# Differential attention's output with lane-wise sums, ScalarE's order in the slot loop, and the third route inside batch norm and softmax

## The chip, the cores and the metric

One NeuronCore of a Trainium2 chip runs the whole program in one launch. Five engines work side by side and wait for one another on semaphores: PE (TensorE, matmuls and transposes), VectorE (DVE), ScalarE (ACT), GpSimd (POOL) and SyncE (SP, which here only issues DMAs). The metric is the device time of one execution in microseconds (us), as a median over runs.

## What is computed

Four layers, each of the form `x = x + attention(norm(x)) * silu(experts(norm(x)))`, on 2048 tokens of 128 features, in float32. The change touches the end of the attention of layer 2, the experts of layer 2 (soft slots) and the routing of layer 3:

```python
# layer 2, attention: two causal softmaxes per head, 16 heads of 8
attn = a1 - lam * a2
out = einsum('bhqk,bhkd->bhqd', attn, v)
rms = mean(out * out, axis=-1)                       # over the 8 values of a head
out = out * rsqrt(rms + 1e-6) * head_norm_w * (1 - LAMBDA_INIT)
return out @ Wo.T + bo
# layer 2, experts: 64 experts x 32 slots = 2048 logits for each token
logits = (x @ phi_w.T + phi_b)
D = softmax(logits over the 32 slots);  C = softmax(logits over the 64 experts)
X_tilde = einsum('tznp,tzd->npd', D, x)
...                                                  # experts on the slots: Y_tilde
Y = einsum('tznp,npH->tzH', C, Y_tilde)
# layer 3, attention: batch norm of q, k, v over all tokens, then causal softmax, two projections
xa = (xa - mean) * rsqrt(var + EPS) * gamma + beta
# layer 3, experts: one shared expert, and one of seven chosen for each token
idx = top_k(softmax(x @ Wg[:, :7]), 1)
```

## The kernel before

The activations lie with the 128 features on the partitions ("lanes") and the 2048 tokens along the free axis. Work is cut into four chunks of 512 tokens (`TURNS`, index `c`) or 16 blocks of 128 (`BLK`). Every stage is one `nc.Block()`: each engine has its own program in it, written by hand in the order in which it is to run, and all engines meet at a barrier at its end. Nothing schedules; what an engine does next is the next line of its program. `ins.then_inc(sem, 1)` raises a semaphore when an instruction ends, `engine.wait_ge(sem, n)` stops the engine until it stands at n. `core.ps` is PSUM with eight banks of 128 x 512 floats; `core.work`, `core.big_a` and `core.big_b` are large areas of SBUF that the stages share out anew.

The stages that matter here, in order:

- `differential_output` (the output stage). `rope[:, 0]` and `rope[:, 1]` hold the two unnormalised products, `rope[:, 2]` and `rope[:, 3]` rows from which the softmax sums are formed. PE forms the sums with 32 narrow matmuls (L2384) that put tokens on the partitions; VectorE inverts them (L2312) and multiplies lambda in; GpSimd spreads each head's number over its 8 columns (L2345); PE transposes that back to lanes (L2395), and VectorE scales from PSUM (L2323 to L2326). ScalarE squares (L2374), PE takes mean squares with narrow matmuls (L2404), ScalarE forms the inverse root with Ln and Exp, GpSimd spreads it again, PE transposes it (L2413), VectorE normalises (L2330), PE projects (L2420), ScalarE stores (L2369).
- `slots_in` (the slot loop) runs over 16 blocks n. PE forms 2048 logits of block n + 2 in four pieces (L2535), and ScalarE stores each piece (`store`, L2593). VectorE takes maxima over slots (L2648, "expert maxima") and over experts (L2654) and subtracts the first (L2658, `d1_ready`); ScalarE takes Exp (`exp_dispatch`, L2597); VectorE sums it (L2667) and inverts (L2669); GpSimd multiplies (L2698), and PE adds the block into the slots (`add_slots`, L2551). For the other softmax GpSimd subtracts the maxima (`shift`, L2692), ScalarE takes Exp (`exp_combine`, L2601), GpSimd adds the two halves of 1024 columns (the half sum, L2703, `half_ready`), VectorE reduces them (the half-slot reduction, L2678), and PE transposes the block (`turn`, L2544), which ScalarE stores (L2609) and SyncE spills.
- `route(core, 3)` (the third route): logits of eight experts (L911), tokens turned to rows (L916, four PSUM banks), and then VectorE alone: softmax, the maximum, gates, and a prefix count that gives each token its row in the slots. Every VectorE step waits for the one before it (`then`). In the middle PE counts (L921, L922).
- `batchnorm_attention`: LoRA products (L2870), 12 projections of 512 columns (L2878), which ScalarE copies (L2892) and VectorE takes statistics of (L2908); then aggregates and the final scale. GpSimd meanwhile sends 16 blocks of token rows to their slots in DRAM (`send_row`, L493).
- `causal_softmax`, eight rounds, in which VectorE takes maxima (L3053), weighs (L3068) and copies (L3061, L3075, L3079).
- `shared_expert` (L1336 to L1373), in which GpSimd and SyncE have nothing to do, and `gathered_experts`, which reads the rows that were sent.

## Time and profile before

| | us |
|---|---|
| median of 3 runs | 1551.79 (1550.33 to 1552.62) |
| the profiled execution, its own time | 1551.08 |
| its span, first to last instruction | 1549.3 |

| engine | busy us | share of the span |
|---|---|---|
| PE | 1177.5 | 76% |
| VectorE | 886.3 | 57% |
| GpSimd | 664.7 | 43% |
| ScalarE | 580.6 | 37% |

### The profile page before, as it was taken

The numbers are of one execution on the slowest core, as the hardware profiler recorded it, in microseconds if no ns is written. First come the engines' busy times: TensorE is split into PE (matmuls) and PEld (weight loads), VectorE is DVE, ScalarE is ACT, GpSimd is POOL, SyncE is SP. The second block draws the span as 40 slices with busy tenths as digits, with TensorE's granted clock in tenths as the row PEclk, the third lists the DMA queues.
The fourth block names the chain that finished last, engine by engine and source line by source line (L and its number), as shares of the span: only waits on it lengthen the run. The fifth ranks groups of instructions, "written<-read, shape, count | busy, mean of one in ns | idle before, by whom it ended". The sixth has DMA issues, their size and how long they took to land. (4 is left out here: it accounts for less than half of the span.)

```text
span 1549.3 us, 22310 instructions
## 1 busy us (share of the span) xinstructions
PE 1177.5 (76%) x8632; PEld 795.8 (51%) x8632; DVE 886.3 (57%) x1502; ACT 580.6 (37%) x1156; POOL 664.7 (43%) x639
## 2 busy tenths in 40 slices
PE   5135869986588688687999997798788669857864
PEld 3013647875365477643555555533333338635554
DVE  2775953333665311267778773379899849355222
ACT  3013113222277444242555554145556540225221
POOL 0016522332245166344555553158677828030162
PEclk8557999997689899898999998589899979968898
DMA  4901002002001255303000000001111238010242
GB/s 167 368 29 43 1 22 62 24 26 60 1 19 40 92 179 176 120 0 137 3 2 3 2 3 2 1 27 81 55 82 82 82 123 338 11 33 1 70 131 92
DMA packets 49580, 107.98 MB, mean 70 GB/s; under 512 B 6147, under 2 KB 35715, under 8 KB 44326
## 3 DMA queue, kind: packets, MB, share of 16 engines
q1 hardware_dynamic: 38838, 74.65, 13.5%
q0 software_dynamic: 10640, 31.93, 6.2%
q8 instruction: 69, 1.13, 0.3%
q14 instruction: 33, 0.27, 0.1%
HBM read 75.92 MB, written 40.32 MB: 75 GB/s over the span
## 5 line engine op out<-in xcount | busy, mean ns | idle before, releaser
L2190 DVE TENSOR_REDUCE work<-banks 128x3 f32<-128x384 f32 x256 | 124.6, 551 | 53.3 <-PE banks L2079 53.3
L493 POOL DMA_INDIRECT slots<-work,slot_of x80 | 78.9, 987 | 146.7 <-SPq L523 68.8
L2147 ACT ACTIVATE work<-banks 128x384 f32<-128x384 f32 x256 | 104.9, 495 | 98.3 <-PE banks L2102 98.3
L2235 POOL TENSOR_SCALAR_AFFINE_SELECT work<-work 128x512 f32<-128x512 f32 x128 | 78.6, 638 | 63.3 <-ACT work L2147 63.3
L1471 PE MATMUL banks<-work 128*128 128x256 f32 x296 | 75.4, 399 | 38.2 <-DMA work<-in_l_rows,work 38.2
L1559 POOL DMA_INDIRECT choice_out<-work x74 | 72.0, 973 | 42.5 <-DVE work L1535 21.3
L2692 POOL TENSOR_TENSOR work<-work 128x2048 f32<-128x2048 f32 x16 | 72.8, 4547 | 27.8 <-DVE work L2658 27.8
L1276 DVE TENSOR_TENSOR work<-work,banks 128x384 f32<-128x384 f32 x64 | 31.2, 488 | 89.2 <-PE banks L1211 77.0
L1471 PEld LDWEIGHTS banks<-work 128*128 128x128 f32 x296 | 55.4, 197 | 51.2 <-issue 26.7
L1288 POOL DMA_INDIRECT choice_out<-work x40 | 38.5, 963 | 94.3 <-DVE work L1268 84.6
L2535 PE MATMUL banks<-big_a,xn 128*128 128x512 f32 x128 | 76.4, 681 | 0.0
L2544 PE MATMUL banks<-const,work 128*128 128x128 f32 x256 | 41.3, 330 | 46.2 <-ACT work L2601 46.2
L2219 POOL TENSOR_TENSOR work<-big_b,const 128x256 f32<-128x256 f32 x64 | 42.7, 671 | 58.6 <-PE banks L2102 58.6
L2544 PEld LDWEIGHTS banks<-const,work 128*128 128x128 f32 x256 | 37.0, 173 | 59.4 <-ACT work L2601 59.4
L2065 PE MATMUL banks<-masked_bf,ident_bf 128*128 128x256 bf16 x256 | 55.2, 285 | 14.8 <-POOL work L2219 6.1
L2593 ACT ACTIVATE work<-banks 128x512 f32<-128x512 f32 x64 | 38.1, 597 | 75.3 <-PE banks L2535 75.2
L2698 POOL TENSOR_TENSOR work<-work 128x2048 f32<-128x2048 f32 x16 | 58.3, 3645 | 15.6 <-DVE work L2669 15.6
L1532 DVE TENSOR_TENSOR work<-banks,work 128x256 f32<-128x256 f32 x23 | 9.8, 425 | 94.7 <-PE banks L1479 94.7
L1833 DVE TENSOR_TENSOR work<-work,const 128x512 f32<-128x512 f32 x64 | 41.9, 697 | 34.5 <-ACT work L1779 34.5
L1779 ACT ACTIVATE work<-banks 128x384 f32<-128x384 f32 x128 | 53.3, 529 | 19.2 <-PE banks L1704 19.0
L1479 PEld LDWEIGHTS banks<-work 128*128 128x128 f32 x480 | 59.2, 192 | 2.0
L2551 PE MATMUL banks<-work,big_a 128*128 128x512 f32 x128 | 60.0, 613 | 0.0
(436 smaller groups left out, 3077.8 us busy)
## 6 DMA issues: line engine op xcount, KB each, us to landing
combine<-big_b SPq DMA_DIRECT2D x16, 1024.0 KB, 3.8
big_a<-combine SPq DMA_DIRECT2D x12, 1024.0 KB, 6.9
work<-choice_out SPq DMA_DIRECT2D x20, 256.0 KB, 4.3
work<-slots SPq DMA_DIRECT2D x37, 130.0 KB, 3.0
big_a<-in_expert_w SPq DMA_DIRECT2D x1, 4096.0 KB, 15.2
big_b<-combine SPq DMA_DIRECT2D x4, 1024.0 KB, 5.9
slots<-in_empty SPq DMA_DIRECT2D x1, 2990.0 KB, 28.6
slots<-in_empty SPq DMA_DIRECT2D x1, 2600.0 KB, 10.5
```

The lines of the kernel that those rows point to most:

```text
L493: return pool.indirect_dma_start(core.dram[f"slots{layer}"], bass.IndirectOffsetOnAxis(ap=core.slot_of[:, n:n + 1], axis=0), core.rows_sen ...
L1471: pe.matmul(pair(m)[:, h, :], lhsT=w1[:, m % RING, h, :], rhs=x_t[:, m % 2, :], start=True, stop=True).then_inc(in_ready, 1)
L1479: mm = pe.matmul(ps[:, OUT_BANK + m % 2, s * D:(s + 1) * D], lhsT=hid[:, m % 2, at:at + P], rhs=w2[:, m % RING, h, :], start=(h == 0 and s ...
L1559: pool.indirect_dma_start(choice_out, bass.IndirectOffsetOnAxis(ap=to, axis=0), y[:, m % LONG, s * D:(s + 1) * D], None).then_inc(y_sent[m ...
L2147: act.activation(pt[:, w % P_RING, g, :], ps[:, banks_of["turned", n], 0:W3], ACT.Exp).then_inc(exp_ready, 1)
L2190: dve.tensor_reduce(m[:, j, g, :], ps[:, banks_of["score", n], 0:W3].rearrange("p (a k) -> p a k", a=3), AX.X, ALU.max, negate=True).then_ ...
L2235: ins = pool.affine_select(a, a, [[0, GROUPS], [1, P]], ALU.is_ge, 0.0, base=0, channel_multiplier=-1)
L2535: pe.matmul(ps[:, bank, :], lhsT=core.xn[:, m * P:(m + 1) * P], rhs=phi[:, part(c)], start=False, stop=True).then_inc(logit_ready, 1)
L2544: mm = pe.transpose(ps[:, bank, b * P:(b + 1) * P], logit[:, n % RING, at:at + P], core.c("ident"))
L2551: mm = pe.matmul(ps[:, SLOT_BANK + c, :], lhsT=xt[:, n * P:(n + 1) * P], rhs=disp[:, n % 2, part(c)], start=(n == 0), stop=(n == BLK - 1), ...
L2692: pool.tensor_tensor(a, a, per_slot(m2[:, m % 2]), ALU.subtract).then_inc(d2_ready, 1)
L2698: pool.tensor_tensor(a, a, per_expert(r1[:, n % 2]), ALU.mult).then_inc(disp_ready, 1)
```

## The change

In `differential_output` the narrow sum matmuls and all transposes go. A matrix `sum_to_lanes`, which GpSimd fills at the start from the constant `sum_of_head`, makes one matmul of 512 columns deliver each head's sum on all 8 lanes of that head; the same holds for the mean squares, with the constant `headmean`. ScalarE inverts with Ln and Exp, lambda becomes one number for each lane (three small VectorE operations), the square moves from ScalarE to GpSimd, and each result has two PSUM banks. In `slots_in` ScalarE stores two logit pieces, takes `exp_combine`, and stores the other two, and GpSimd's half sum waits for one semaphore more. The body of `route` becomes a class `Route` whose VectorE program is a generator: each `yield` stands where an engine would wait for its own step, and `advance(steps, k)` emits the next k steps. Routes 0 and 1 run it at one go, with the same instructions as before. The third route's stage is gone: its PE and ScalarE parts stand at the head of batch norm (with two token banks instead of four), its 45 VectorE steps stand between the statistics, the aggregates and the first rounds of softmax. Softmax keeps its tiles in `big_a`, the route in `big_b`. The row sends move to `shared_expert`.

```diff
 def differential_output(core, rope):
 ...
         def _(dve):
 ...
+            dve.tensor_tensor(lam[:, 0:HEADS], lam[:, 0:HEADS], core.c("mean_of_head"), ALU.mult).then_inc(lam_spread, 1)
+            dve.wait_ge(lam_spread, 1)
+            dve.tensor_reduce(lam_of_lane, lam[:, 0:HEADS], AX.X, ALU.add).then_inc(lam_spread, 1)
+            dve.wait_ge(lam_spread, 2)
+            dve.tensor_scalar(lam_of_lane, lam_of_lane, float(HD), None, ALU.mult).then_inc(lam_spread, 1)
 ...
             def scale(c):
                 k = c % 2
-                dve.wait_ge(wide_turned, c + 1)
-                if c >= 2:
-                    dve.wait_ge(sq_ready, c - 1)
+                dve.wait_ge(inv_ready, c + 1)
                 first = o[:, c, :]
-                dve.tensor_tensor(first, rope[:, 0, chunk(c)], ps[:, FACTOR_BANK + 2 * k, :], ALU.mult)
-                dve.tensor_tensor(second[:, k, :], rope[:, 1, chunk(c)], ps[:, FACTOR_BANK + 2 * k + 1, :], ALU.mult).then_inc(scaled, 1)
+                dve.tensor_tensor(first, rope[:, 0, chunk(c)], inv[:, k, 0, :], ALU.mult)
+                dve.scalar_tensor_tensor(second[:, k, :], rope[:, 1, chunk(c)], lam_of_lane, inv[:, k, 1, :], ALU.mult,
+                                         ALU.mult).then_inc(scaled, 1)
 ...
         def _(pool):
-            pool.wait_ge(lam_applied, 1)
+            pool.tensor_copy(sum_to_lanes.rearrange("p (h d) -> p h d", d=HD),
+                             core.c("sum_of_head").unsqueeze(2).broadcast_to([P, HEADS, HD])).then_inc(spread_ready, 1)
             for c in range(TURNS):
+                pool.wait_ge(o_ready, c + 1)
                 if c >= 2:
 ...
+                    pool.wait_ge(ms_ready, c - 1)
+                pool.tensor_tensor(osq[:, c % 2, :], o[:, c, :], o[:, c, :], ALU.mult).then_inc(sq_ready, 1)
 ...
+            def invert(c):
+                k = c % 2
+                act.wait_ge(sums_ready, c + 1)
+                if c >= 2:
+                    act.wait_ge(scaled, c - 1)
+                act.activation(inv[:, k], ps[:, SUM_BANK + 2 * k:SUM_BANK + 2 * k + 2, :], ACT.Ln).then_inc(log_ready, 1)
+                act.wait_ge(log_ready, c + 1)
+                act.activation(inv[:, k], inv[:, k], ACT.Exp, scale=-1.0).then_inc(inv_ready, 1)
 ...
             for c in range(TURNS + 2):
                 if c < TURNS:
-                    act.wait_ge(o_ready, c + 1)
-                    act.activation(osq[:, c % 2, :], o[:, c, :], ACT.Square).then_inc(sq_ready, 1)
-                    root(c)
+                    invert(c)
+                if 1 <= c <= TURNS:
+                    root(c - 1)
                 if c >= 2:
                     store(c - 2)
 ...
+            def sums(c):
+                k = c % 2
+                if c >= 2:
+                    pe.wait_ge(log_ready, c - 1)
                 for s in range(2):
 ...
+                    mm = pe.matmul(ps[:, SUM_BANK + 2 * k + s, :], lhsT=sum_to_lanes, rhs=rope[:, 2 + s, chunk(c)], start=True, stop=True)
+                mm.then_inc(sums_ready, 1)
 ...
 def slots_in(core, phi, factor, slots):
 ...
             for n in range(BLK):
                 if n + 2 < BLK:
-                    store(n + 2)
+                    store(n + 2, range(NC // 2))
+                exp_combine(n)
+                if n + 2 < BLK:
+                    store(n + 2, range(NC // 2, NC))
                 if n % TB == 0 and n > 0:
                     widen(n // TB - 1)
-                exp_combine(n)
                 store_turned(n)
 ...
                 pool.wait_ge(e2_ready, n + 1)
+                if n + 1 < BLK:
+                    pool.wait_ge(d1_ready, n + 2)
                 if n >= 1:
                     pool.wait_ge(s2_ready, n)
 ...
+def advance(steps, count):
+
+    for _ in range(count):
+        next(steps, None)
 ...
+        def then(ins):
+
+            steps[0] += 1
+            now = steps[0]
+            ins.then_inc(step, 1)
+            yield
+            dve.wait_ge(step, now)
 ...
 def batchnorm_attention(core):
 ...
         def _(pe):
+            r.tensor_front(pe)
             pe.wait_ge(lora_loaded, 64)
 ...
+            r.tensor_count(pe, r.taken, 1)
 ...
         def _(act):
+            r.scalar_front(act)
 ...
         def _(dve):
+            steps.append(r.vector(dve))
             dve.wait_ge(core.loaded["w3"], 16)
+            advance(steps[0], 4)
             dve.wait_ge(delta_ready, 1)
 ...
                 dve.bn_stats(stats[:, n // TURNS, n % TURNS, :],
                              qkv[:, n // TURNS, n % TURNS * TW:(n % TURNS + 1) * TW]).then_inc(stats_ready, 1)
+                advance(steps[0], 2)
 ...
+            advance(steps[0], BN_TAIL)
             dve.wait_ge(sd_ready, 1)
 ...
-def causal_softmax(core, area, qkv, scale, shift, y, first, second):
+def causal_softmax(core, area, qkv, scale, shift, y, first, second, steps):
 ...
                     maxima(i + 2)
+                advance(steps, 2)
                 if 0 <= i + 1 < BATCH:
                     weigh(i + 1)
+                advance(steps, 1)
 ...
 def build(nc, dram):
 ...
-        route(core, 3)
         batchnorm_attention(core)
```

`BN_TAIL` is 9. PE in the output stage, before: L2384 are the sums, L2395 the transposes of the spread factors, L2404 the mean squares, L2413 the transposes of the spread roots.

```order
L2384 MATMUL banks<-const,big_b 128x16 x32
L2395 MATMUL banks<-const,work 128x128 x16
L2404 MATMUL banks<-const,work 128x16 x4
L2395 MATMUL banks<-const,work 128x128 x8
L2404 MATMUL banks<-const,work 128x16 x4
L2413 MATMUL banks<-const,work 128x128 x4
```

And after, for the same stage: L2454 are the sums, L2461 a mean square, L2467 a projection.

```order
L2454 MATMUL banks<-big_b,work 128x512 x4
L2461 MATMUL banks<-work,const 128x512
L2454 MATMUL banks<-big_b,work 128x512 x2
L2461 MATMUL banks<-work,const 128x512
L2467 MATMUL banks<-work,small 128x512
```

The sums of all tokens no longer stand ahead of everything; those of one chunk stand ahead of the mean square of the chunk before.

ScalarE at the start of the slot loop, before: L2597 is `exp_dispatch`, L2593 `store`, L2601 `exp_combine`, L2609 `store_turned`.

```order
L2584 ACTIVATE big_a<-banks 128x512 x3
L2597 ACTIVATE work<-work 128x2048
L2593 ACTIVATE work<-banks 128x512 x4
L2601 ACTIVATE work<-work 128x2048
L2609 ACTIVATE big_b<-banks 128x512 x4
```

And after (L2643, L2639, L2647 and L2655 are the same four in this order of naming):

```order
L2630 ACTIVATE big_a<-banks 128x512 x3
L2643 ACTIVATE work<-work 128x2048
L2639 ACTIVATE work<-banks 128x512 x2
L2647 ACTIVATE work<-work 128x2048
L2639 ACTIVATE work<-banks 128x512 x2
L2655 ACTIVATE big_b<-banks 128x512 x4
```

`exp_combine` moved ahead of the third and fourth store.

VectorE in batch norm, before:

```order
L2904 TENSOR_TENSOR work<-small,banks 128x128 x3
L2905 TENSOR_TENSOR work<-small,banks 128x128
L2908 BN_STATS work<-work 128x6 x12
L2912 BN_AGGR work<-work 128x2 x3
L2914 TENSOR_TENSOR work<-work,small 128x3
```

And after, the first rows of the same stretch; the rows on `big_b` are steps of the route:

```order
L2954 TENSOR_TENSOR work<-small,banks 128x128 x3
L2955 TENSOR_TENSOR work<-small,banks 128x128
L2958 BN_STATS work<-work 128x6
L1046 TENSOR_REDUCE big_b<-big_b 128x16
L1047 RECIPROCAL big_b<-big_b 128x16
L2958 BN_STATS work<-work 128x6
L1048 TENSOR_TENSOR big_b<-big_b 128x112
L976 TENSOR_REDUCE big_b<-big_b 128x16
```

Two steps of the route now stand behind each of the 12 statistics.

## Rows read from the trace of the kernel before

**Rows 1.** Busy us (and instructions) of each engine, clock, DMA, by stage

```profile
core 0: us, PE busy (x) PEld busy (x) DVE busy (x) ACT busy (x) POOL busy (x), PEclk, DMA share, GB/s
958.70:1004.70 46.00, 36.22 (x152) 30.39 (x152) 16.38 (x27) 7.10 (x17) 7.47 (x12) 0.57 0.01 1
1004.70:1249.80 245.10, 196.36 (x608) 90.58 (x608) 211.46 (x104) 137.32 (x172) 176.14 (x48) 0.91 0.17 69
...
1349.40:1372.10 22.70, 11.53 (x52) 10.88 (x52) 12.06 (x56) 2.48 (x5) 0.00 (x0) 0.58 0.00 1
...
1431.10:1455.60 24.50, 23.43 (x96) 14.20 (x96) 8.28 (x12) 6.06 (x9) 0.00 (x0) 0.93 0.00 1
```

**Rows 2.** Timeline: start us, us, engine line op; end of the output stage

```profile
1003.81 0.69 ACT L2369 ACTIVATE s<-banks,small 128x512 f32<-128x512 f32 x1 [1.28 <-PE banks L2420]
```

**Rows 3.** Groups by line and form: busy us, mean ns, idle before

```profile
L2326 DVE TENSOR_TENSOR work<-work 128x512 f32<-128x512 f32 x4 | 2.8, 693 | 0.1
...
L1942 POOL TENSOR_TENSOR work<-work,const 128x512 f32<-128x512 f32 x16 | 20.3, 1270 | 40.5 <-ACT work L1934 40.5
...
L2593 ACT ACTIVATE work<-banks 128x512 f32<-128x512 f32 x64 | 38.1, 597 | 75.3 <-PE banks L2535 75.2
...
L2597 ACT ACTIVATE work<-work 128x2048 f32<-128x2048 f32 x16 | 30.8, 1924 | 0.9 <-DVE work L2658 0.9
```

**Rows 4.** Columns as rows 1: L2878's matmuls at the lower, then the higher clock

```profile
1379.30:1382.80 3.50, 3.43 (x4) 1.51 (x5) 0.70 (x2) 0.60 (x1) 2.79 (x3) 0.50 0.17 57
1383.00:1392.00 9.00, 9.00 (x21) 3.71 (x19) 6.40 (x10) 5.97 (x10) 6.87 (x8) 0.97 0.16 52
```

**Rows 5.** Groups by line and form, slot loop, VectorE's two waits

```profile
L2667 DVE TENSOR_REDUCE work<-work 128x64 f32<-128x2048 f32 x16 | 36.4, 2274 | 6.2 <-ACT work L2597 6.2
...
L2678 DVE TENSOR_REDUCE work<-work 128x32 f32<-128x1024 f32 x16 | 31.5, 1966 | 14.1 <-POOL work L2703 13.6
```

**Rows 6.** Timeline of the slot loop: half sums and reductions

```profile
1034.13 4.42 POOL L2703 TENSOR_TENSOR work<-work 128x1024 f32<-128x1024 f32 x1
...
1135.61 2.27 DVE L2648 TENSOR_REDUCE work<-work 128x64 f32<-128x2048 f32 x1
...
1135.92 2.38 POOL L2703 TENSOR_TENSOR work<-work 128x1024 f32<-128x1024 f32 x1 [2.38 <-ACT work L2601]
...
1233.72 1.91 DVE L2678 TENSOR_REDUCE work<-work 128x32 f32<-128x1024 f32 x1 [2.25 <-POOL work L2703]
...
1244.47 1.89 DVE L2678 TENSOR_REDUCE work<-work 128x32 f32<-128x1024 f32 x1 [6.06 <-POOL work L2703]
```

**Rows 7.** Timeline of the third route

```profile
1349.45 6.93 PE L911 MATMUL banks<-small,xn 128*128 128x8 f32 x32 [3.60 <-PEq L206]
...
1356.23 3.64 PE L916 MATMUL banks<-const,xn 128*128 128x128 f32 x16
1356.42 0.29 DVE L1032 COPY work<-banks 128x128 f32<-128x128 f32 x1 [8.54 <-PE banks L911]
...
1364.14 0.27 DVE L982 COPY work<-banks 128x120 f32<-128x120 f32 x1 [1.22 <-issue]
...
1371.44 0.18 DVE L1023 CAST weights_of<-work 128x14 uint32<-128x14 f32 x1
```

**Rows 8.** Timeline of batch norm: LoRA, projections, first statistics, last step

```profile
1376.16 1.65 PE L2870 MATMUL banks<-work 64*128 64x128 f32 x6 [12.08 <-DMA work<-in_lora_proj_b]
...
1379.37 12.66 PE L2878 MATMUL banks<-xn,work 128*128 128x512 f32 x24 [1.14 <-DVE work L2905]
...
1382.12 0.69 DVE L2908 BATCH_NORM_STATS2 work<-work 128x6 f32<-128x512 f32 x1 [2.79 <-ACT work L2892]
...
1394.84 0.16 DVE L2918 TENSOR_TENSOR work<-small,work 128x3 f32<-128x3 f32 x1
```

**Rows 9.** Timeline of softmax, third round's maxima

```profile
1405.59 0.62 DVE L3053 TENSOR_REDUCE work<-banks 128x1 f32<-128x128 f32 x2 [1.92 <-PE banks L2999]
```

**Rows 10.** Last row send in batch norm (timeline); landing of all 80 (L493)

```profile
1391.85 0.96 POOL L493 DMA_INDIRECT slots<-work,slot_of  x1 [0.30 <-issue]
...
DMA to landing us min/median/max: 2.3/2.3/2.6
```

More of the change, by code:

```diff
@@ L865, in route @@
 def route(core, layer):
     nc, ps = core.nc, core.ps
-    name = f"route{layer}"
-    area = Area(core)
-    T = lambda: area.take(E, BLK)
-    V = lambda: area.take(BLK)
-    logit, prob, sel1, sel2, t1, t2, gate = (T() for _ in range(7))
-    m, s, r, p1, p2, w1, w2, q = (V() for _ in range(8))
-    lead = core.c("first").rearrange("p (e b) -> p e b", e=E)
-    logits_ready, step, shifted, exped, count_ready, counted, e2 = (
-        core.sem(f"{name}_{n}") for n in ("logits", "step", "shifted", "exp", "count", "counted", "exp2"))
@@ L892, in route @@
-    part, ends = area.take(E), area.take(E)
-    part_int = area.take(E).bitcast(I32)
-    base, taken, other = area.take(E, BLK), area.take(E, BLK), area.take(E, BLK)
-    ends_too = area.take(E)
-    slot = area.take(CHOICES, BLK)
-    if layer != 0:
-        NT, EXPERTS = TILES[layer], E if layer == 1 else E - 1
-        passed, expert_of = area.take(NT, EXPERTS), area.take(NT)
+    r = Route(core, layer, Area(core).take, {"logits": 0, "tokens": (5, 6, 7, 1), "rounds": 2, "before": ps[:, 3, 0:P], "in_block": ps[:, 4, 0:P]})
@@ L1025, in _ @@
-            logits = ps[:, 0, 0:P].rearrange("p (b e) -> p e b", e=E)
-            n = E if layer != 3 else E - 1
-            dve.wait_ge(logits_ready, 1)
-            if layer == 1:
-                dve.wait_ge(core.loaded["rows"], 16 * ROWS)
-                then(dve.tensor_tensor(logit, logits, core.row(3 * P, E * BLK).rearrange("p (e b) -> p e b", e=E), ALU.add))
-            else:
-                then(dve.tensor_copy(logit, logits))
-            then(dve.tensor_reduce(m, over(logit[:, 0:n, :]), AX.X, ALU.max))
@@ L1351, in _ @@
                 output(c)
+        @block.gpsimd
+        def _(pool):
+            pool.wait_ge(core.loaded["slots3"], 16)
+            for n in range(BLK):
+                send_row(pool, core, 3, n).then_inc(rows_in_slots, 16)
+            pool.wait_ge(rows_in_slots, 16 * BLK)
         @block.scalar
@@ L3091, in _ @@
                     store_s((i - 4) // 2)
+            for _ in steps:
+                pass
 def store(core):
```

592 lines of the change are left out of this document (305 added, 287 removed).

## Prediction

> **What bounds the kernel now.** The program is one chain of stages closed by barriers, so a stage is worth what its own last wait is worth. I first cut the span at the barriers [rows 1]: the output stage of differential attention (46.0 us), the loop over soft slots (245.1), the third route (22.7) and the shared expert (24.5) are where the edit works; batch norm and softmax lie between the last two. The rest of the span runs the same instructions in the same order. Then I read each stage in the order of time.
>
> The output stage is a serial chain: it opens at 958.7 and its last store ends at 1004.5 [rows 2], while VectorE is busy for 16.4 of 46.0 us, ScalarE for 7.1 and GpSimd for 7.5 [rows 1]. No engine is full; the handing on is the cost. The slot loop is the opposite: VectorE is busy for 211 of 245 us [rows 1], and what it loses is read from what ended its idle time: 6.2 us in front of L2667 waiting for ScalarE's exponential, 14.1 us in front of L2678 waiting for GpSimd's half sum [rows 5]. Of the 14.1, the last two blocks hold 2.25 and 6.06 [rows 6], which belong to the emptying pipeline. So 6.2 + 14.1 - 8.3 = 12.0 us can be had inside the loop. In the third route VectorE walks 45 short steps, one behind the other, with GpSimd idle and PE done after 11.5 of 22.7 us [rows 1].
>
> **The output stage.** Out go 32 narrow sum matmuls, the reciprocal, GpSimd's spreading copies and all transposes; in come, for each of four chunks, two matmuls of 512 columns, Ln and Exp over 1024 columns, three VectorE operations, a square on GpSimd, one matmul, Ln and Exp over 512, a scaling, the projection and the store. A matmul of 512 columns took 3.43/2 = 1.72 us at the lower clock (0.50 granted) and 9.0/10.5 = 0.86 at the higher (two instructions each) [rows 4]. The 1024-column ScalarE pass has no row; 0.60 for 512 and 1.92 for 2048 bound it [rows 3], and the line between them gives 1.04. VectorE is 0.69, the square 1.27 [rows 3]. The copy that spreads the sum matrix is under 1.27 and over nothing; I take 0.5. The three lambda operations added on VectorE touch 16 columns and run while PE and ScalarE do chunk 0; were that cover gone they would cost well under 1 us. First chunk: 0.5 + 2 x 1.72 + 2 x 1.04 + 3 x 0.69 + 1.27 + 1.3 (between the clocks) + 2 x 0.60 + 0.69 + 1.3 + 0.60 = 14.4, plus an estimated 1.2 for eight handovers: done at 974.3. The other three follow at a pace between ScalarE's own 2 x 1.04 + 3 x 0.60 = 3.9 us and PE's 4 x 1.72 = 6.9 at the lower clock. I take 5.6, nearer to the PE end, since PE issues in order and waits for each square before the next sums. End: 974.3 + 16.8 = 991.1 against 1004.5, a gain of **13**; the ends of the pace give 18 and 9.
>
> Against this speaks a row: GpSimd's half sum of 1024 columns took 4.42 us beside VectorE's two-input subtraction and 2.38 beside a reduction [rows 6]. The new scaling reads both inputs from SBUF, where one came from PSUM, and the square reads SBUF too; a square that becomes ready while the next chunk is scaled may thus be held by up to 3 x 0.69 = 2.1 us. The Trainium skill, "SBUF — State Buffer", section "Who interferes with whom", states it as an exclusive lock: a VectorE operation with two SBUF inputs and a GpSimd operation that reads SBUF block one another, and the one issued second waits for the whole of the first. The trace agrees in the half sum, whose 2.04 us of stretch is nearly that whole subtraction. If all squares but the last are held in full, the stage loses 3 x 1.3 to 3 x 2.1, about 4 us more of the gain; this is a rival below.
>
> **The slot loop.** ScalarE's order becomes two logit stores, Exp of the combine block, two stores, instead of four stores and then Exp. Before, one period could close as a ring: Exp, PE's transposes, slot sums, four logit pieces, the last store, Exp again. The Exp of 1.92 us [rows 3] now runs beside the last two pieces, so the ring has slack and VectorE's own work sets the period. Queued behind the earlier Exp are two stores; VectorE needs them only at its next expert maxima, which come after three long operations, so they are covered. The widening of every fourth block also moves behind Exp. GpSimd's half sum gets a new wait, for the subtraction of block n+1; behind it stand the next shift and, through it, the next Exp on ScalarE. It costs nothing where the half sum was late anyway (released by ScalarE at 1135.92, while L2648 had begun at 1135.61) [rows 6]. Elsewhere it starts about 0.1 us after the subtraction ends and lasts 2.38 against 2.27 of the reduction beside it [rows 6], so VectorE waits some 0.2 us a period: 15 x 0.2 = 3.0. I leave 1.5 for periods in which PE's clock falls. Gain 12.0 - 3.0 - 1.5 = **7.5**; the ends are 0 (the waits were the clock's doing) and 10.5 (a wait of 0.1 only, no such period).
>
> **The third route.** Its stage goes. Its PE part stands at the head of batch norm: logits end at 1349.45 + 6.93, the transposes add 3.64 [rows 7], and two token banks instead of four cost PE about 0.4. Then the LoRA products, 1379.37 - 1376.16 = 3.2 until the first projection [rows 8]: that starts at 1363.6 instead of 1379.37. The LoRA loads, issued at the same block's start, are hidden behind the logits. From the first projection the stage needed 15.6 us (to 1394.84 + 0.16) [rows 8]. Now VectorE does two route steps behind each of 12 statistics. The 45 steps ran from 1356.42 to 1371.62 with 1.22 us of waiting for the count [rows 7]: (15.2 - 1.2)/45 = 0.31 each. So: 2.75 to the first statistics (1382.12 - 1379.37); 12 x (0.69 + 2 x 0.31) = 15.7; 1.2 for the count, at which VectorE stops in the ninth round (on PE it stands behind all projections, and those are over by then); 0.5 for the aggregates, an estimate; nine tail steps, 2.8, of which a little lies under ScalarE's Ln and Exp, so 2.5; two steps, 0.6, at the end. Together 23.3: over at 1386.9 instead of 1395.0. The last 8 steps, 2.5 us, fall into the first three rounds of softmax, where VectorE waited up to 1.92 us for PE [rows 9]; I charge 0.4. Gain 8.1 - 0.4 = **7.7**; 5 if all eight steps and a longer count wait show, 10 if PE reaches the higher clock early. ScalarE's token copies are the same four, beside PE.
>
> **The sends.** The 16 row sends leave batch norm, where they were hidden, for the shared expert: 16 x (0.96 + 0.30) + 2.3 to land = 22.5 us [rows 10] under a stage of 24.5 [rows 1]. **Nothing**, or 1 us if the stage starts at the higher clock and shrinks below the sends. Routes 0 and 1 keep their instructions.
>
> **The sum.** 13 + 7.5 + 7.7 = 28.2. The profiled execution took 1551.08 us (its span 1549.3), 0.7 under the median of the runs: 1522.9, and 1523.6 as a median.
>
> **Rivals.** (1) Squares and scalings hold one another up in every chunk: +4, 1527.6. For it: the half sum's 4.42; against: ScalarE's inversion spaces the scalings. (2) PE stays at the lower clock through the output stage, as it did for the narrow work there (mean 0.57) [rows 1]: pace 6.9, 3 x 1.3 more, 1527.5. (3) The loop's waits came from the clock and not from ScalarE's order: 1531.1. For it: the slot loop had a mean grant of 0.91 [rows 1]. (4) The route's steps are not hidden and the sends stick out: 1523.6 + 3 + 1 = 1527.6. (5) The slower end: TensorE falls to the lower clock inside the slot loop, because it now waits elsewhere. A period's eight 512-column matmuls alone then take 8 x 0.86 = 6.9 us more, past VectorE's work; beyond 28.2/6.9, some 4 of 16 periods, the kernel is slower; at 7 periods it is 1523.6 + 48.3 = 1571.9. Against it: PE's wait in a period gets shorter. (6) PE reaches the higher clock at once in the output stage: pace 3.9, 3 x 1.7 less, 1518.5.
>
> **How the numbers follow.** Forecast 1523.6 (its own range 1516 to 1530): 0.50. Rivals 1, 2 and 4, around 1527.5, or two of them together, near 1531.5: 0.24. Rival 3: 0.10. Rival 6, also with the full 10.5 and 10 of the other parts, down to 1512: 0.09. Rival 5: 0.04. Most parts failing at once, within 0.2% of before (about 3 us, what a measurement of this kernel can tell from no change): 0.03. So faster by over 0.2% 0.93, within 0.2% 0.03, slower 0.04. The range 1512 to 1535 leaves out rival 5, the last case and the worst sums of low ends.
>
> **What the profile after would show.** Output stage 32 to 33 us long, its matmuls all 512 wide. In the loop, the idle time in front of the half-slot reduction about 0.2 us a period except at the end, and almost none behind the dispatch Exp; the half sum near 2.4 us everywhere. No stage between slots and batch norm; batch norm about 37 us, one VectorE stop of about 1.2 us in its ninth statistics. Shared expert 24 to 25 us, ended by VectorE and not by GpSimd. I am wrong if the two idle times in the loop stay above 8 us together (without the end), if the granted clock in it falls below 0.9, or if the output stage lasts over 38 us.

## The result and the profile after

The changed kernel took 1507.45 us (median of 4 runs, 1505.61 to 1511.90) against 1552.20 us (4 runs) for the kernel before: ratio 0.9716, 95% interval 0.9692 to 0.9740. The direction was as forecast, the size was not: 44.7 us were gained, 28.2 were forecast, and the time lies under the stated range of 1512 to 1535. Run again later beside other kernels, the change gave 1510.95 us (6 runs) against 1548.70 (11 runs), ratio 0.9738 (0.9705 to 0.9772), a gain of 37.8 us.

The profiled executions differ by 1549.3 - 1503.9 = 45.4 us. Cut at the first instruction of each stage, the difference falls as follows (us; "opening" is the slot loop from its first instruction to VectorE's first expert maxima, "loop" goes on to the last sum of experts):

| stage | before | after | gain | forecast |
|---|---|---|---|---|
| ahead of the output stage | 958.8 | 957.3 | 1.5 | 0 |
| output stage | 46.0 | 28.5 | 17.5 | 13 |
| slot loop, opening | 12.6 | 8.0 | 4.6 | 0 |
| slot loop, loop | 218.2 | 210.0 | 8.2 | 7.5 |
| end of the slot loop, norm, slot experts, slots out | 113.9 | 111.7 | 2.2 | 0 |
| third route and batch norm | 46.5 | 35.5 | 11.0 | 8.1 |
| softmax | 35.2 | 35.2 | 0.0 | -0.4 |
| shared expert | 24.5 | 24.5 | 0.0 | 0 |
| gathered experts, store | 93.7 | 93.3 | 0.4 | 0 |

In the kernel after, busy time by stage (columns as in [rows 1]) is this: output stage, opening, loop without its first ten us, batch norm with the route, softmax.

```profile
957.30:985.76 28.46, 20.61 (x32) 7.76 (x32) 13.99 (x28) 15.76 (x21) 4.87 (x5) 0.78 0.01 0
985.76:993.79 8.03, 6.85 (x18) 2.36 (x19) 0.00 (x0) 2.98 (x5) 0.00 (x0) 1.00 0.01 3
...
1004.01:1203.75 199.74, 166.98 (x532) 77.51 (x531) 191.86 (x93) 121.21 (x152) 157.58 (x46) 0.94 0.19 79
1315.44:1350.92 35.48, 26.67 (x84) 17.77 (x84) 17.76 (x68) 10.06 (x19) 0.00 (x0) 0.64 0.02 6
1350.92:1386.14 35.22, 28.67 (x128) 19.26 (x128) 21.87 (x78) 20.19 (x57) 0.00 (x0) 0.84 0.00 1
```

Against [rows 1], the output stage has 32 instead of 152 TensorE instructions, ScalarE's work has doubled to 15.8 us, and the granted clock has risen from 0.57 to 0.78. The timeline of the stage (start, us, engine, line) answers to [rows 2] and [rows 3]:

```profile
961.44 1.02 ACT L2423 ACTIVATE work<-banks 128x1024 f32<-128x1024 f32 x1 [2.09 <-PE banks L2454]
...
965.82 1.04 POOL L2411 TENSOR_TENSOR work<-work 128x512 f32<-128x512 f32 x1 [8.25 <-DVE work L2390]
966.20 1.20 DVE L2386 TENSOR_TENSOR work<-big_b,work 128x512 f32<-128x512 f32 x1 [0.47 <-ACT work L2425]
...
971.92 1.02 PE L2467 MATMUL banks<-work,small 128*128 128x512 f32 x2
...
974.44 0.67 ACT L2437 ACTIVATE s<-banks,small 128x512 f32<-128x512 f32 x1
...
975.57 1.48 POOL L2411 TENSOR_TENSOR work<-work 128x512 f32<-128x512 f32 x1 [5.66 <-DVE work L2390]
...
980.62 0.69 ACT L2437 ACTIVATE s<-banks,small 128x512 f32<-128x512 f32 x1
...
982.72 0.67 ACT L2437 ACTIVATE s<-banks,small 128x512 f32<-128x512 f32 x1
...
984.82 0.69 ACT L2437 ACTIVATE s<-banks,small 128x512 f32<-128x512 f32 x1 [1.43 <-PE banks L2467]
```

L2437 is the store of a chunk: the first begins 17.1 us after the opening, the last 10.4 us later. That is 3.5 us per chunk on average, but 6.2, 2.1 and 2.1 one by one. L2467 at 971.92 is the projection that the first store needs; it is over 1.5 us before that store begins. In the slot loop, the groups by line and form that answer to [rows 5], and below them from the timeline the last two half-slot reductions, that answer to [rows 6]:

```profile
L2715 DVE TENSOR_REDUCE work<-work 128x64 f32<-128x2048 f32 x16 | 36.3, 2268 | 0.0
L2726 DVE TENSOR_REDUCE work<-work 128x32 f32<-128x1024 f32 x16 | 31.0, 1937 | 13.3 <-POOL work L2753 13.3
```

```profile
1201.93 1.91 DVE L2726 TENSOR_REDUCE work<-work 128x32 f32<-128x1024 f32 x1 [2.54 <-POOL work L2753]
1212.69 1.92 DVE L2726 TENSOR_REDUCE work<-work 128x32 f32<-128x1024 f32 x1 [6.07 <-POOL work L2753]
```

The wait for ScalarE's exponential has gone from 6.2 to 0.0 us. The wait for the half sum is 13.3 - 2.54 - 6.07 = 4.7 us without the end, in 14 blocks of 0.34 each: it has changed from stops of 0.1 to 2.1 us, and none in the first four blocks, into a short one in every period.

The timeline of batch norm answers to [rows 7] and [rows 8]: first projection, first statistics, one later round (L2958 the statistics, L1051 and L1052 route steps), the wait for the count, the last step and softmax's first instruction.

```profile
1329.62 13.29 PE L2931 MATMUL banks<-xn,work 128*128 128x512 f32 x24 [1.06 <-DVE work L2955]
...
1332.36 0.69 DVE L2958 BATCH_NORM_STATS2 work<-work 128x6 f32<-128x512 f32 x1 [2.80 <-ACT work L2940]
...
1338.03 0.69 DVE L2958 BATCH_NORM_STATS2 work<-work 128x6 f32<-128x512 f32 x1
1338.63 0.26 DVE L1051 TENSOR_TENSOR big_b<-big_b 128x112 f32<-128x112 f32 x1
...
1338.93 0.34 DVE L1052 TENSOR_REDUCE big_b<-big_b 128x16 f32<-128x112 f32 x1
...
1339.19 0.68 DVE L2958 BATCH_NORM_STATS2 work<-work 128x6 f32<-128x512 f32 x1
...
1343.60 0.27 DVE L987 COPY big_b<-banks 128x120 f32<-128x120 f32 x1 [0.82 <-issue]
...
1350.45 0.16 DVE L2970 TENSOR_TENSOR work<-small,work 128x3 f32<-128x3 f32 x1
1350.92 2.22 ACT L3007 ACTIVATE big_a<-work 128x512 f32<-128x512 f32 x3 [2.38 <-PEq L2910]
```

The first projection starts 14.2 us after the stage's opening and the first statistics 2.74 us later, as worked out ahead. The round shown takes 1339.19 - 1338.03 = 1.16 us, where 0.69 + 2 x 0.31 = 1.31 had been charged: its first step starts 0.60 us after the statistics did, before their 0.69 are over, and the second 0.30 us behind the first. The stage is over sooner.

### The profile page after: what moved, and what is told of

Read it like the earlier page. It is cut to its first block and busy times, and to the rows that moved or that the text cites. A ratio compares the mean times of both kernels' runs of the same rounds, so it can differ in the third digit from the quotient of the medians.

```text
span 1503.9 us, 22057 instructions
## 1 busy us (share of the span) xinstructions
PE 1152.6 (77%) x8512; PEld 766.6 (51%) x8512; DVE 879.7 (58%) x1503; ACT 587.1 (39%) x1160; POOL 652.9 (43%) x632
## 5 line engine op out<-in xcount | busy, mean ns | idle before, releaser
L1537 PE MATMUL banks<-work 128*128 128x256 f32 x296 | 76.6, 404 | 38.3 <-DMA work<-in_l_rows,work 37.8
L1625 POOL DMA_INDIRECT choice_out<-work x74 | 72.0, 972 | 43.4 <-DVE work L1601 23.2
L2581 PE MATMUL banks<-big_a,xn 128*128 128x512 f32 x128 | 72.0, 645 | 0.0
L2597 PE MATMUL banks<-work,big_a 128*128 128x512 f32 x128 | 60.3, 615 | 1.1 <-POOL work L2746 0.6
L2181 PE MATMUL banks<-work 128*32 128x256 f32 (+1 forms) x1024 | 55.5, 335 | 6.0 <-POOL work L2301 5.7
## 6 DMA issues: line engine op xcount, KB each, us to landing
slots<-in_empty SPq DMA_DIRECT2D x1, 2990.0 KB, 29.3
```

Source lines behind the costliest of these rows:

```text
L1537: pe.matmul(pair(m)[:, h, :], lhsT=w1[:, m % RING, h, :], rhs=x_t[:, m % 2, :], start=True, stop=True).then_inc(in_ready, 1)
L1625: pool.indirect_dma_start(choice_out, bass.IndirectOffsetOnAxis(ap=to, axis=0), y[:, m % LONG, s * D:(s + 1) * D], None).then_inc(y_sent[m ...
L2581: pe.matmul(ps[:, bank, :], lhsT=core.xn[:, m * P:(m + 1) * P], rhs=phi[:, part(c)], start=False, stop=True).then_inc(logit_ready, 1)
L2597: mm = pe.matmul(ps[:, SLOT_BANK + c, :], lhsT=xt[:, n * P:(n + 1) * P], rhs=disp[:, n % 2, part(c)], start=(n == 0), stop=(n == BLK - 1), ...
```

## Experiments

**Each part alone.** The parts touch different functions, so each goes into the kernel before by itself.

```
a_only:  before, with the new differential_output
b_only:  before, with the new slots_in
cd_only: before, with the new Route, batchnorm_attention, causal_softmax, shared_expert
```

> The kernel before with the new output stage alone; slot loop, third route and sends as before. Theory (dense 512-column matmuls bring TensorE to the higher clock in the output stage, and it keeps that clock across the barrier): output stage 28 to 30 us instead of 46.0, and the opening of the slot loop, from its first TensorE instruction to the first expert maxima, 8.0 us instead of 12.6, though its order is the old one; together 22 us, 1530. Rival (the shorter opening belongs to the new order in the slot loop): opening 12.6 us, gain 17.5, 1534.

> The kernel before with the new orders of the slot loop alone. Theory: the opening stays at 12.6 us (old output stage in front of it), the loop from the first to the last sum of experts falls from 208.0 to 199.7 us, a gain of 8 us, 1544. Rival (the loop's waits came from the clock that the old output stage left behind): the loop stays near 208, 1551; second rival (the opening is the new order's): 13 us gained, 1539.

> The kernel before with the third route inside batch norm and softmax and the row sends in the shared expert, nothing else. Theory: from the first logits of the route to the first ScalarE scaling of softmax 35.5 us instead of 46.5, softmax and shared expert unchanged at 35.2 and 24.5 us: a gain of 11 us, 1541. Rival (part of the 11 us came from the clock as the other changes left it): 35.5 becomes 37 to 38 us, 1543 to 1544.

Beside the kernel before (1547.90 us, 12 runs): a_only 1529.91, ratio 0.9902 (0.9868 to 0.9936); b_only 1535.08, 0.9932 (0.9900 to 0.9964); cd_only 1535.35, 0.9919 (0.9890 to 0.9948). The medians give gains of 18.0, 12.8 and 12.6 us, 43.4 together, near the 44.7 and 37.8 of the whole. The intervals are some 5 us to either side for each part, so a loss of a few us between the parts is not excluded. By stages, the output stage is 27.4 us in a_only and the loop's first to last sum of experts 200.0 in b_only (208.0 before, 199.7 after), as in the changed kernel. Route and batch norm took 32.1 us in cd_only and not the 35.5 expected; why is told below.

The opening contradicts the theory written down for a_only, though its 1530 us in all came true. The opening was 8.0 us there, but it was 8.1 in b_only too, behind the old output stage, which is why b_only came out under the 1544 of its theory. In b_only all that runs up to there is the code of the kernel before. So neither the new output stage nor the new order of the loop is needed for it. Here are the opening in the kernel before, and in b_only:

```profile
1004.75:1017.38 12.63, 11.99 (x18) 3.42 (x19) 0.00 (x1) 2.99 (x5) 0.00 (x0) 0.50 0.00 2
```

```profile
1002.48:1010.55 8.07, 6.85 (x18) 2.36 (x19) 0.00 (x0) 2.99 (x5) 0.00 (x0) 1.00 0.01 3
```

The instructions are the same 18 on TensorE; the granted clock is 0.50 in the one, TensorE's lower level (1.2 GHz) throughout, and 1.00 in the other, the higher one (2.4 GHz).

**Does the opening belong to the change?** Two kernels were run once more, and one got a pause of GpSimd squares in front of the loop (13 us of it, as measured).

```
             pool.tensor_tensor(osq[...], o[...], o[...], ALU.mult).then_inc(sq_ready, 1)
+            pool.wait_ge(y_stored, TURNS)
+            for n in range(10):
+                pool.tensor_tensor(osq[:, n % 2, :], o[:, n % TURNS, :], o[:, n % TURNS, :], ALU.mult).then_inc(paused, 1)
+                pool.wait_ge(paused, n + 1)
```

> The changed kernel with ten more squares on GpSimd, one behind the other, at the end of the output stage, so that TensorE stands idle for about 12 us in front of the slot loop. Theory (the opening of the slot loop runs at the clock that TensorE brings to it): after the pause the opening takes about 12.6 us instead of 8.0, and the kernel is 12 + 4.6 us slower than the changed one, about 1524. Rival (the opening is shorter for another reason): 8.0 us, 1519.

> The kernel before once more, unchanged. Theory (the opening of the slot loop takes 8.0 or 12.6 us by where TensorE's clock happens to stand, for the same code): either may come, and stages whose code is the same differ by 1 to 5 us from the first profile of this kernel. Rival (each kernel has its own opening): 12.6 us again, and the stages as they were to within 0.5 us.

> The changed kernel once more, unchanged, beside the version above on the same chip. Theory (the openings of 8.0 us in its first profile came by the clock and not by the change): loop 199.7, batch norm with the route 35.5, output stage 28 to 30.8 as before; the opening of the slot loop may be 8 or up to 12.7 us. Rival (the opening belongs to the change): 8.0 us.

after_pause took 1528.66 us, ratio 0.9883 (0.9847 to 0.9919), with an opening of 12.7. That is what the theory asked for, but it decides little, since the same opening came without a pause. Over the sixteen profiles:

| granted clock in the opening | opening, us | kernels |
|---|---|---|
| 0.50 to 0.53 | 12.6 to 12.7 | before, before_again, cd_only, after_pause, double_sums |
| 0.60 | 12.7 | tail2, old_act_order, steps_behind |
| 0.68, 0.69 | 10.2 to 11.2 | after_again, no_half_wait, best3, sums_ahead |
| 0.82 | 9.5 | square_act |
| 1.00 | 8.0 to 8.1 | after, a_only, b_only |

The changed kernel itself had 8.03 in its first profile and 11.15 in its second. So the 4.6 us of the table above are where TensorE's clock stood in that execution, and the change is not needed for them. The mean hides where in the stretch the higher level fell: in steps_behind, 0.60 in all, it was 0.50 from 1000.00 to 1004.00, while the logits were formed, and the time is that of 0.50. Whether the new output stage makes a shorter opening likelier is not shown: behind the old one, one of four profiles has it under 12 us, behind the new one (after_pause left out) seven of eleven. before_again (1553.07 us, one run) kept the opening at 12.7, as its rival said, and all its other stages within 1.5 us of the first profile; alone it decides nothing.

**Which half of the loop's edit carries it.** no_half_wait takes GpSimd's new wait out, old_act_order takes ScalarE's new order out.

```
no_half_wait (GpSimd):
-                if n + 1 < BLK:
-                    pool.wait_ge(d1_ready, n + 2)
old_act_order (ScalarE):
-                    store(n + 2, range(NC // 2))
-                exp_combine(n)
-                if n + 2 < BLK:
-                    store(n + 2, range(NC // 2, NC))
+                    store(n + 2)
                 if n % TB == 0 and n > 0:
                     widen(n // TB - 1)
+                exp_combine(n)
```

> The changed kernel without GpSimd's new wait (the half sum starts as soon as ScalarE's exponential is there), ScalarE's new order kept. Theory (the gain of the loop is ScalarE's order alone, and the wait costs the 0.34 us that VectorE stops in front of each half-slot reduction): those stops vanish, a period falls from 13.13 to 12.86 us and the loop from 199.7 to about 195.7. Rival (the wait keeps half sum and subtraction apart, and without it they hold one another): subtraction or half sum gets longer, the period stays at 13.1 or grows, loop 200 or more.

> The changed kernel with ScalarE's old order in the slot loop (four logit stores and the widening ahead of the combine exponential), GpSimd's new wait kept. Theory (ScalarE's order carries the gain of the loop): loop 206 to 211 us instead of 199.7, with VectorE waiting again for the dispatch exponential. Rival (GpSimd's wait carries it): loop near 200.

With the old order of ScalarE the loop took 206.9 us (1523.92 us in all, ratio 0.9844, 0.9789 to 0.9899; the output stage, at 0.70 granted, and the opening, at 0.60, were longer too). VectorE waits for the exponential again, and no less for the half sum (groups by line and form):

```profile
L2713 DVE TENSOR_REDUCE work<-work 128x64 f32<-128x2048 f32 x16 | 36.3, 2271 | 5.2 <-ACT work L2643 4.9
L2724 DVE TENSOR_REDUCE work<-work 128x32 f32<-128x1024 f32 x16 | 31.6, 1973 | 14.0 <-POOL work L2751 14.0
```

Without the wait the loop took 195.6 us, 4.1 less than after (1506.25 us, ratio 0.9741, 0.9709 to 0.9774). So ScalarE's order carries the gain, 12.4 us of it (208.0 to 195.6), and the new wait gives a third of that back; with ScalarE's old order it had brought 1.1 (208.0 to 206.9). This stands on the loops of single profiles. The times of whole runs do not resolve 4.1 us: the ratio of 0.9741 is not under the 0.9716 and 0.9738 of the changed kernel. The half sums of both kernels (ns: least, median, most), after first, then no_half_wait with a stretch of its timeline:

```profile
L2753 POOL TENSOR_TENSOR work<-work x16: 2355/2364/2377, 1012.9 to 1210.3; 128x1024 f32<-128x1024 f32 x16
```

```profile
L2751 POOL TENSOR_TENSOR work<-work x16: 2361/4417/4426, 1014.3 to 1210.0; 128x1024 f32<-128x1024 f32 x16
```

```profile
1052.75 2.34 DVE L2706 TENSOR_TENSOR work<-work 128x2048 f32<-128x2048 f32 x1
1052.90 4.42 POOL L2751 TENSOR_TENSOR work<-work 128x1024 f32<-128x1024 f32 x1
...
1055.01 2.27 DVE L2696 TENSOR_REDUCE work<-work 128x64 f32<-128x2048 f32 x1
...
1057.35 1.95 DVE L2726 TENSOR_REDUCE work<-work 128x32 f32<-128x1024 f32 x1
```

This is the surprise of the study. The wait keeps every half sum at its short 2.36 us; without it nearly every one takes 4.42, held beside the subtraction. Yet the long one is the better one: it ends at 1057.32, within 0.04 us of when VectorE is free for it (1055.01 + 2.27), while the short one starts after the subtraction and the semaphore, and leaves VectorE idle for 0.34 us. The Trainium skill, "SBUF — State Buffer", section "Who interferes with whom", says that a VectorE instruction with two inputs in SBUF contends with a GpSimd instruction that reads SBUF, and that the order of issue decides which of them is blocked. The trace agrees: the half sum that starts 0.15 us behind the subtraction of 2.34 us is longer by 2.05 us and the subtraction is not.

The trace of the kernel before had shown it already. Behind its first half sum, 4.42 us from 1034.13 [rows 6], VectorE goes from the expert maxima to the half-slot reduction with no stop:

```profile
1036.24 2.27 DVE L2648 TENSOR_REDUCE work<-work 128x64 f32<-128x2048 f32 x1
...
1038.59 1.92 DVE L2678 TENSOR_REDUCE work<-work 128x32 f32<-128x1024 f32 x1
```

Its first three periods, with half sums of 4.42, 4.17 and 3.65 us, took 12.84 to 12.88 us, as those of no_half_wait do; the later, longer ones have short half sums that come late, behind ScalarE's exponential.

**What a route step costs, and where.** steps_behind puts the 24 steps from between the statistics behind the aggregates; tail2 moves seven of the nine steps behind the aggregates into softmax.

```
steps_behind:
-                advance(steps[0], 2)
-            advance(steps[0], BN_TAIL)
+            advance(steps[0], 2 * 3 * TURNS + BN_TAIL)
tail2:
-BN_TAIL = 9
+BN_TAIL = 2
```

> The changed kernel with the 24 route steps that lie between the batch norm statistics put behind the aggregates instead. Theory (a step between two statistics costs VectorE less than the 0.31 us that it costs in a row of its own, since neither waits for the other's result): batch norm from first projection to softmax grows from 21.3 us to about 12 x 0.86 for the statistics + 2.75 + 33 x 0.31 + the count's 1.2 + 1.5 = 26 us, 5 us more. Rival (a step costs 0.31 us wherever it stands, and the prediction's 23.3 was too long for another reason): the same 21.3 us, but for the statistics' idle time of 12 x 0.17, so 23.3.

> The changed kernel with two route steps instead of nine behind the batch norm aggregates, so that 15 instead of 8 fall into softmax. Theory (VectorE's steps in softmax lie in its waits for TensorE, and those behind the aggregates lie on the path): batch norm, from first projection to the opening of softmax, 21.3 - 7 x 0.29 = 19.3 us, softmax 35.2 as before. Rival (softmax has no room for more than eight): softmax longer by up to 2 us, no net gain.

Route and batch norm came in two sizes for the same code, again with the clock: 35.4 to 35.6 us in after, after_again, after_pause, no_half_wait and old_act_order, and in cd_only, double_sums, sums_ahead and square_act

```profile
1352.18:1384.23 32.05, 22.73 (x84) 15.69 (x84) 17.51 (x68) 9.99 (x20) 0.00 (x0) 0.77 0.02 7
```

with 0.77 granted instead of 0.64. From the stage's opening to the first projection these take 12.9 us instead of 14.2, and from there to the first statistics 1.79 instead of 2.74. tail2 and steps_behind, with 0.78 and 0.73, have this shorter head too, so they go against 32.05. In steps_behind (1519.73 us, one run) the stage is 37.1 us, 5.1 more: the statistics run 0.86 us apart, and the steps stand in a row behind them (timeline: two of the statistics, then the first and the last step of the row; below it the stage's row by windows):

```profile
1350.30 0.69 DVE L2958 BATCH_NORM_STATS2 work<-work 128x6 f32<-128x512 f32 x1 [0.16 <-ACT work L2940]
...
1351.15 0.69 DVE L2958 BATCH_NORM_STATS2 work<-work 128x6 f32<-128x512 f32 x1 [0.16 <-ACT work L2940]
...
1354.02 0.27 DVE L1046 TENSOR_REDUCE big_b<-big_b 128x16 f32<-128x112 f32 x1
...
1364.83 0.29 DVE L1021 TENSOR_TENSOR big_b<-big_b 128x128 f32<-128x128 f32 x1
```

```profile
1328.75:1365.89 37.14, 23.22 (x84) 16.08 (x84) 19.82 (x68) 9.95 (x19) 0.00 (x0) 0.73 0.02 6
```

33 steps from 1354.02 to 1365.12, less a 1.33 us wait for the count, are 0.30 us each; 24 of them are 7.1 us, of which 5.1 vanish between the statistics. A step there costs about 0.1 us net. Part of this is seen in the lines: without steps VectorE idles 0.16 us in front of each of these statistics, and a step can start before the statistics ahead of it have ended. In tail2 (1508.41 us, ratio 0.9740, 0.9708 to 0.9772) the stage is 30.5 us, 1.5 under 32.05 where 2.0 were expected. Its two rows, route and batch norm, then softmax:

```profile
1325.37:1355.90 30.53, 22.71 (x84) 15.67 (x84) 15.98 (x58) 9.95 (x19) 0.00 (x0) 0.78 0.03 7
1355.90:1391.20 35.30, 26.98 (x128) 17.76 (x128) 23.04 (x88) 20.33 (x56) 0.00 (x0) 0.90 0.00 1
```

Softmax stands at 35.3 us with 0.90 granted; with eight steps it is 34.2 to 34.9 in the seven profiles with 0.87 to 0.92. So the seven more steps cost it 0.4 to 1.1 us, and of the 1.5 as much is left: neither the theory's free cover nor the rival's full 2 us. A gain of that size does not show in whole runs (0.9740 against 0.9716 and 0.9738).

**What paces the output stage.** double_sums issues each sum matmul twice, square_act puts the square back on ScalarE, sums_ahead issues the sums two chunks ahead.

```
double_sums (TensorE):
-                for s in range(2):
+                for s in (0, 1, 0, 1):
square_act: GpSimd's square out, and on ScalarE behind invert(c):
+                act.activation(osq[:, c % 2, :], o[:, c, :], ACT.Square).then_inc(sq_ready, 1)
sums_ahead (TensorE):
             sums(0)
+            sums(1)
-                if c + 1 < TURNS:
-                    sums(c + 1)
+                if c + 2 < TURNS:
+                    sums(c + 2)
```

> The changed kernel with each 512-column sum matmul of the output stage issued twice, so that TensorE does 16 sum matmuls instead of 8 there (eight more of 512 columns, 6.9 us at the higher and 13.8 at the lower clock). Theory (the stage is paced by ScalarE's six passes and the handing on, with TensorE waiting): the first chunk ends 1 to 2 us later, later chunks hide theirs, stage 30 to 33 us instead of 27.4 to 30.8. Rival (TensorE's matmuls set the pace, as the prediction had it): 36 to 42 us.

> The changed kernel with the square of the output stage back on ScalarE, behind the inversion of its chunk; GpSimd only copies the sum matrix. Theory (ScalarE's passes and the handing on set the pace): ScalarE gets 4 x 0.6 us more and its next inversions wait for VectorE's sum, so the stage is 2 to 5 us longer than 29.2, 31 to 34. Rival (squares on GpSimd and scalings on VectorE hold one another and set the pace): the stage is 1 to 3 us shorter, 26 to 28.

> The changed kernel with the sum matmuls of a chunk issued two chunks ahead instead of one, so that the third chunk's no longer stand behind the first mean square on TensorE. Theory (ScalarE's chain sets the stage; the third inversion started 1.0 us late because of that order): stage about 1 us shorter, 27 to 29 us. Rival (the mean squares, now behind more sums, come later at the lower clock): no change or 1 us longer.

With its own code the stage takes 27.4 to 30.9 us as the granted clock goes from 0.85 to 0.69, roughly in step (27.4 at 0.85, 29.1 and 29.3 at 0.82, 28.5 at 0.78, 30.1 at 0.76, 30.8 at 0.70, 30.9 at 0.69). Against this scale, first double_sums, then square_act:

```profile
958.44:991.87 33.43, 25.57 (x48) 9.70 (x48) 14.04 (x28) 15.77 (x21) 5.30 (x5) 0.86 0.01 0
```

```profile
957.22:990.82 33.60, 23.17 (x32) 7.51 (x32) 13.57 (x28) 17.83 (x25) 0.26 (x1) 0.72 0.01 0
```

Eight more matmuls at 0.86 granted make the stage 6.0 us longer than a_only at 0.85, of some 6.9 us that they take at the higher clock. That is above the 30 to 33 of the theory and below the 36 to 42 of the rival: by this scale most of TensorE's work there is on the path, only not at the price that was charged. square_act (1509.95 us, one run) is about 3 us longer than the same stage at a like clock. Its scalings (L2386) all took 0.69 us, so the holding was gone, and the stage was no shorter; but ScalarE had 2.1 us more to do, so this run alone does not part the two. That the holding does not set the pace is read from the trace after: one scaling and one square longer there, by 0.5 and 0.4 us. sums_ahead (1502.43 us, one run) had 28.3 us at 0.86 granted, no gain over a_only's 27.4 at 0.85; best3 below, with the same order, had 27.0 at 0.85. Whether the order gains anything stays open.

**A version from these.** best3 is the changed kernel without GpSimd's wait, with BN_TAIL = 2 and the sums two ahead, run beside the changed kernel on one chip.

> The changed kernel without GpSimd's new wait, with two route steps behind the aggregates instead of nine, and with the sums two chunks ahead. Theory (three gains in three stages add: 4.1 in the loop, 1.5 to 2 in batch norm, up to 1 in the output stage): 6 us under the changed kernel run beside it. Rival (gains of that size are lost in where TensorE's clock stands in each stage): within 2 us.

It took 1504.47 us (6 runs, 1502.25 to 1507.35), ratio to before 0.9715 (0.9692 to 0.9738), where after_again had 1510.95 (1498.36 to 1512.58) and 0.9738 (0.9705 to 0.9772). The medians are 6.5 us apart, as the theory has it, though the intervals overlap, and 0.9715 is no gain on the 0.9716 of the changed kernel's first measurement. So the runs do not show the gain; the stages of the two profiles, 8.2 us apart, do in part: the loop 195.7 against 199.7 us, route and batch norm 34.0 against 35.5 (0.65 and 0.64 granted), softmax 35.3 against 35.3, and the output stage 27.0 against 29.3 (0.85 and 0.82), where the clock may be the reason.

## Why the prediction was right in its direction and short in its size

Between the 28.2 us forecast and the 45.4 of the two profiles lie 17.2: 8.7 in stages that the edit does not touch, 4.5 in the output stage, 2.9 in the route, 0.7 in the loop and 0.4 in softmax. The edited stages alone gained 36.7, near the 37.8 of the second measurement. Three steps failed: the pace of the output stage, the price of a route step between two statistics, and the nothing that was put for the other stages.

- **Output stage, 13 forecast, 17.5 found.** The step that failed is the pace: "I take 5.6, nearer to the PE end". From the first store to the last it is 3.5 us per chunk, under the 3.9 named as the lower end. A chunk's whole work was charged between two stores, but in ScalarE's program three inversions and two roots stand ahead of the first store, so less is left behind it. For the same reason the first chunk was charged too little: its store was to have ended 15.6 us after the opening (14.4 + 1.2). By then only its projection was over (972.94); the store waited its turn on ScalarE and ended after 17.8. The 5.6 also leaned to a TensorE at the lower clock; it had 0.78, and at the lowest mean seen, 0.69, the stage still took 30.9, not 32.4. Rival 6 (pace 3.9, a gain of 18) came nearest in its number and had been given 0.09; that is luck, as its condition did not hold: the granted clock was 0.50 from 957.30 to 962.00 and 0.67 from 975.00 to 980.00. Rival 2 (lower clock all through) came in none of the profiles.
- **Rival 1 did not come in its size.** The scaling of 1.20 and the square of 1.48 in the timeline above, against 0.69 and 1.04, are 0.5 and 0.4 us in the whole stage, where up to 2.1 per chunk had been charged.
- **Slot loop, 7.5 forecast, 8.2 found,** by the mechanism named. ScalarE's order was worth 12.4 us where 12.0 had been counted. The new wait cost 4.1, or 0.27 us a period, where 0.2 a period and 3.0 in all had been charged, and no period was lost to the clock, for which 1.5 had been left; these two misses nearly cancel. Rival 3 (the waits were the clock's) falls: the loop is granted 0.94 in both kernels, and old_act_order brings 206.9 back. One sentence was wrong, that the new wait "costs nothing where the half sum was late anyway": with ScalarE's new order the half sum is late nowhere but at the end, and the wait costs in every period.
- **The opening and the stages whose code is the same: 0 forecast, 8.7 found** (1.5 + 4.6 + 2.2 + 0.4). The opening is shown to go with the granted clock and to be short without the change too. The 1.5 us ahead of the edit lie within what these executions spread (954.5 to 961.7 us there). The 2.2 at the end of the loop and behind it are not settled: 113.9 us in all four profiles with the old loop, 111.7 to 114.1 with the new. This part belonged into the range: the forecast took its own stages from one execution each and gave a spread only to the edited ones.
- **Route in batch norm, 8.1 forecast, 11.0 found.** The head of the stage was right for this execution (14.2 us to the first projection, 2.74 to the first statistics); at 0.77 granted it is shorter, and the gain would be 14.4. The term that was mis-sized is 12 x (0.69 + 2 x 0.31) + 1.2 = 16.9, measured 14.9, and 13.7 in the executions at 0.77: a step between two statistics costs about 0.1 us, not the 0.31 of the row in which it stood. The tail (3.6 charged) took 3.35. The handover to softmax took 0.31 us instead of 0.95; in every profile with the sends still in batch norm it is 0.65 to 0.95, in almost all others 0.3, but which part of the edit does it was not taken apart.
- **Softmax and the sends.** Softmax with its eight steps took the 35.22 us that it took without (0.84 and 0.85 granted), where 0.4 had been charged. The shared expert is 24.47 us in both kernels, with 0.93 granted, so the sends are hidden there as forecast. At 1.00 they are not: the stage took 22.77 us without them in b_only, and with them 23.74 to 23.80 in nine profiles (24.70 in cd_only). First b_only, then no_half_wait:

```profile
1415.44:1438.21 22.77, 21.73 (x96) 13.60 (x96) 8.27 (x12) 6.06 (x9) 0.00 (x0) 1.00 0.00 1
1386.77:1410.57 23.80, 21.73 (x96) 13.60 (x96) 8.27 (x12) 6.05 (x9) 15.41 (x16) 1.00 0.14 46
```

  This is the 1 us that the prediction named for a stage at the higher clock; it rests on one profile without the sends.
- **Rivals 4 and 5** did not come in the first profile after. The loop's granted clock did not fall, and both hidden pieces of work stayed hidden, the sends only as long as the shared expert ran at 0.93.

## What to carry to other kernels

A wait that keeps two engines from holding one another is worth nothing by itself: ask when the held result is needed. Here the operation that took 2 us longer was ready in time, and the one kept short came 0.34 us late in every period. When a stage is a pipeline of chunks, the time between two results is not one chunk's work: go through each engine's program and count what stands ahead of the first result. Short dependent steps were cheap where they alternated with another chain on the same engine (0.1 us instead of 0.30), so cost them by how they will stand, not by the row in which they stood. And where a stage's time goes by a clock, read the granted clock of the stage before its time; a difference between two single profiles in a stage that the edit does not touch is not a gain.

## What the runs showed of the hardware

The same 18 TensorE instructions of the slot loop's opening took 8.0 us with 1.00 granted and 12.6 with 0.50, and the changed kernel had both 8.03 and 11.15; what decides the level there stays open. Batch norm with the route (32.05 at 0.77, 35.48 at 0.64) and the output stage (27.4 at 0.85, 30.9 at 0.69) spread likewise, so that a stage of one and the same code differs by 3 to 5 us between executions, and whole runs of the changed kernel on one chip by up to 14 (1498.36 to 1512.58).
